# Graph network, two layers: source factor gathers written out, and layer 1's normalisation moved from VectorE to ScalarE

## The edit

In the preparation the 196 indirect gathers of the source factor are written out, read their indices from `src` and write into `a_src` directly, without the two small copies per seven gathers. In layer 1's edge stage the edge's vector comes by two transfers straight into the order that the products need, in six buffers, instead of one transfer and three VectorE copies. x1 is formed by ScalarE as y * ra + off, with off = -mean * ra by one small VectorE instruction; that step stands in ScalarE's list behind the copy of the message's scalars and ahead of the copy of the transposed x1. VectorE's list begins with `norm`, and y has three buffers.

```diff
 # preparation, GpSimd
-                def gather(q):
-                    pool.tensor_copy(idx[:, q.h, :], k["src"][:, bass.ds(q.g * AT, AT)]).then_inc(s_idx, 1)
-                    pool.wait_ge(s_idx, q.g + 1)
...
-                    for j in range(AT):
-                        at = bass.IndirectOffsetOnAxis(ap=idx[:, q.h, j:j + 1], axis=0)
-                        pool.indirect_dma_start(got[:, q.h, j:j + 1], None, t["node_vec1"], at).then_inc(s_got[q.h], 16)
-                def keep(q):
-                    pool.wait_ge(s_got[q.h], (q.u + 1) * 16 * AT)
-                    pool.tensor_copy(k["a_src"][:, bass.ds(q.g * AT, AT)], got[:, q.h, :]).then_inc(s_kept, 1)
-                passes(pool, TILES // AT, [(1, gather), (0, keep)])
+                for j in range(TILES):
+                    h, u = j // AT % 2, j // AT // 2
+                    if j % AT == 0 and u > 0:
+                        pool.wait_ge(s_got[h], u * 16 * AT)
+                    at = bass.IndirectOffsetOnAxis(ap=k["src"][:, j:j + 1], axis=0)
+                    pool.indirect_dma_start(k["a_src"][:, j:j + 1], None, t["node_vec1"], at).then_inc(s_got[h], 16)
 # layer 1 edges, SyncE
-                    for name, to in (("edge_attr_4", e4), ("edge_attr_64", e64)):
+                    for name, to, c0, n in (("edge_attr_4", ye[:, q.h6, :, 0:4], 0, 4), ("edge_attr_4", ye[:, q.h6, :, 4:6], 1, 2),
+                                            ("edge_attr_64", e64[:, q.h, :, :], 0, 64)):
 # layer 1 edges, ScalarE
+                def norm(q):
+                    act.wait_ge(s["off"], q.g + 1)
...
+                    for j in range(2):
+                        for of, c0, n in ((0, S * j, S), (S, 2 * S + VC * j, VC)):
+                            ins = act.activation(x1[:, q.h, c0:c0 + n], y[:, q.h3, j, of:of + n], ACT.Identity,
+                                                 bias=off[:, q.h, j:j + 1], scale=ra[:, q.h, j:j + 1])
+                    ins.then_inc(s["x1"], 1)
                 passes(act, PAIRS, [(6, sources), (1, targets), (1, weights), (2, edges_turned), (-1, summed), (0, mid_turned), (2, network),
-                                    (0, scalars_out), (2, turned), (0, equal)], 5)
+                                    (0, scalars_out), (2, norm), (2, turned), (0, equal)], 5)
 # layer 1 edges, VectorE
 def norm(q):
-                    for j in range(2):
-                        for of, c0, n in ((0, S * j, S), (S, 2 * S + VC * j, VC)):
-                            ins = dve.tensor_scalar(x1[:, q.h, c0:c0 + n], y[:, q.h, j, of:of + n], mv[:, q.h, j, 0:1],
-                                                    ra[:, j:j + 1], ALU.subtract, ALU.mult)
-                    ins.then_inc(s["x1"], 1)
+                    dve.scalar_tensor_tensor(off[:, q.h, :], mv[:, q.h, :, 0], -1.0, ra[:, q.h, :], ALU.mult,
+                                             ALU.mult).then_inc(s["off"], 1)
-                def attributes(q):
-                    dve.wait_ge(s[f"ein{q.h}"], (q.u + 1) * 32 + 32 * last(q))
-                    dve.tensor_copy(ye[:, q.h, :, 0:3], e4[:, q.h, :, 1:4])
-                    dve.tensor_copy(ye[:, q.h, :, 3:5], e4[:, q.h, :, 1:3])
-                    dve.tensor_copy(ye[:, q.h, :, 5:6], e4[:, q.h, :, 0:1]).then_inc(s["ye"], 1)
-                passes(dve, PAIRS, [(1, attributes), (1, product), (2, norm), (4, layer0), (0, vectors_out)])
+                passes(dve, PAIRS, [(2, norm), (1, product), (4, layer0), (0, vectors_out)])
```

More of the change, by code:

```diff
@@ L154, in prepare @@
         below = sb("below", [P, 3, P])
-        idx = sb("a_idx", [P, 2, AT], I32)
-        got = sb("a_got", [P, 2, AT])
         earlier = sb("earlier", [P, PAIRS, 3])
@@ L160, in prepare @@
         s_idf, s_turned, s_ids_up = sem("s_idf"), sem("s_turned"), sem("s_ids_up")
-        s_src, s_idx, s_kept, s_passed = sem("s_src"), sem("s_idx"), sem("s_kept"), sem("s_passed")
+        s_src, s_passed = sem("s_src"), sem("s_passed")
         s_got = [sem("s_got0"), sem("s_got1")]
@@ L272, in _ @@
                 pool.iota(count_i[:, :], pattern=[[0, 1]], base=SPARE, channel_multiplier=1).then_inc(s_const, 1)
-                def gather(q):
-                    pool.tensor_copy(idx[:, q.h, :], k["src"][:, bass.ds(q.g * AT, AT)]).then_inc(s_idx, 1)
-                    pool.wait_ge(s_idx, q.g + 1)
-                    if not (isinstance(q.g, int) and q.g < 2):
-                        pool.wait_ge(s_kept, q.g - 1)
-                    pool.sem_inc(s_passed, 1)
-                    for j in range(AT):
-                        at = bass.IndirectOffsetOnAxis(ap=idx[:, q.h, j:j + 1], axis=0)
-                        pool.indirect_dma_start(got[:, q.h, j:j + 1], None, t["node_vec1"], at).then_inc(s_got[q.h], 16)
-                def keep(q):
-                    pool.wait_ge(s_got[q.h], (q.u + 1) * 16 * AT)
-                    pool.tensor_copy(k["a_src"][:, bass.ds(q.g * AT, AT)], got[:, q.h, :]).then_inc(s_kept, 1)
-                pool.wait_ge(s_src, 1)
-                passes(pool, TILES // AT, [(1, gather), (0, keep)])
+                pool.wait_ge(s_src, 1)
+                for j in range(TILES):
[4 more added lines that the diff above has]
+                    pool.indirect_dma_start(k["a_src"][:, j:j + 1], None, t["node_vec1"], at).then_inc(s_got[h], 16)
+                for h in range(2):
+                    pool.wait_ge(s_got[h], 16 * (TILES // 2))
             @block.tensor
@@ L809, in edges1 @@
         half = sb("g_half", [P, 4])
-        e4 = sb("g_e4", [P, 2, 2, 4])
         e64 = sb("g_e64", [P, 2, 2, 64])
-        ye = sb("g_ye", [P, 2, 2, 6])
+        ye = sb("g_ye", [P, 6, 2, 6])
         al = sb("g_al", [P, 2])
-        y = sb("g_y", [P, 2, 2, FEAT])
+        y = sb("g_y", [P, 3, 2, FEAT])
         stats = sb("g_stats", [P, 2, 6])
@@ L818, in edges1 @@
         rstd = sb("g_rstd", [P, 2, 2])
-        ra = sb("g_ra", [P, 2])
+        ra = sb("g_ra", [P, 2, 2])
+        off = sb("g_off", [P, 2, 2])
         x1 = sb("g_x1", [P, 2, 2 * FEAT])
@@ L845, in edges1 @@
         sump3 = sump[:, 0:2 * AGG1].rearrange("p (j n) -> p j n", j=2)
-        names = ("passed half a2 idx in0 in1 yin0 yin1 ein0 ein1 pad al y st mv var rstd ra x1 ye xTp eTp xT eT f h1p h1 wp wa wb m0 m1 "
+        names = ("passed half a2 idx in0 in1 yin0 yin1 ein0 ein1 pad al y st mv var rstd ra off x1 xTp eTp xT eT f h1p h1 wp wa wb m0 m1 "
                  "dot dots m2 ca cc m3 midTp mid3Tp midT mid3T msgp msgs msg qy eqs sump total0 rows sc0 sc1").split()
@@ L872, in load_edges @@
                     if not first(q, 2):
-                        sp.wait_ge(s["ye"], q.g - 1)
                         sp.wait_ge(s["eTp"], q.g - 1)
@@ L876, in load_edges @@
                         sp.wait_ge(s["pad"], 1)
-                    for name, to in (("edge_attr_4", e4), ("edge_attr_64", e64)):
+                    for name, to, c0, n in (("edge_attr_4", ye[:, q.h6, :, 0:4], 0, 4), ("edge_attr_4", ye[:, q.h6, :, 4:6], 1, 2),
+                                            ("edge_attr_64", e64[:, q.h, :, :], 0, 64)):
                         if last(q):
                             e = 2 * (PAIRS - 1) * P
-                            sp.dma_start(to[:, q.h, 0, :], t[name][e:e + P, :]).then_inc(s[f"ein{q.h}"], 16)
-                            sp.dma_start(to[0:TAIL, q.h, 1, :], t[name][e + P:EDGES, :]).then_inc(s[f"ein{q.h}"], 16)
-                        else:
-                            v = t[name][bass.ds(q.g * (2 * P), 2 * P), :].rearrange("(j p) c -> p j c", j=2)
-                            sp.dma_start(to[:, q.h, :, :], v).then_inc(s[f"ein{q.h}"], 16)
-                passes(sp, PAIRS, [(5, load), (3, load_edges)])
+                            sp.dma_start(to[:, 0, :], t[name][e:e + P, c0:c0 + n]).then_inc(s[f"ein{q.h}"], 16)
+                            sp.dma_start(to[0:TAIL, 1, :], t[name][e + P:EDGES, c0:c0 + n]).then_inc(s[f"ein{q.h}"], 16)
+                        else:
+                            v = t[name][bass.ds(q.g * (2 * P), 2 * P), c0:c0 + n].rearrange("(j p) c -> p j c", j=2)
+                            sp.dma_start(to, v).then_inc(s[f"ein{q.h}"], 16)
+                passes(sp, PAIRS, [(5, load), (3, load_edges)], 5)
             @block.gpsimd
@@ L907, in pad @@
                     if last(q):
-                        pool.wait_ge(s["ye"], q.g - 1)
-                        pool.memset(e4[:, q.h, 1, :], 0.0).then_inc(s["pad"], 1)
+                        pool.wait_ge(s["msg"], q.g - 5)
+                        pool.memset(ye[:, q.h6, 1, :], 0.0).then_inc(s["pad"], 1)
                 def root(q):
@@ L949, in turn_edges @@
                 def turn_edges(q):
-                    pe.wait_ge(s[f"ein{q.h}"], (q.u + 1) * 32 + 32 * last(q))
+                    pe.wait_ge(s[f"ein{q.h}"], (q.u + 1) * 48 + 48 * last(q))
                     if not first(q, 1):
@@ L1070, in equal @@
```

(38 more changed lines are left out.)

## The program it belongs to

```python
# layer 1; x is the normalised output of layer 0, a = node_vec1
s, v = x[:, :64], x[:, 64:].reshape(n, 32, 3)
h_s, h_v = s @ lin1_ws * a / 8, einsum('nci,cd->ndi', v, lin1_wv) * a / sqrt(32)
w1, w2, w3, w4, w5 = split(silu(edge_attr_64 @ fc_w1 / 8) @ fc_w2 / 8, [64, 128, 160, 192])
es, ev = h_s[src], h_v[src]
e0, e1 = edge_attr_4[:, :1], edge_attr_4[:, 1:4]
m_s1, m_s2 = w1 * es * e0, w4 * einsum('eci,ei->ec', ev, e1) / 3
m_v1, m_v2 = (w2 * es)[:, :, None] * e1[:, None, :], w3[:, :, None] * ev * e0[:, :, None]
m_v3 = w5[:, :, None] * cross(ev, e1[:, None, :]) / 2
agg = segment_sum([m_s1, m_s2, m_v1, m_v2, m_v3], dst)
x = layernorm(x + gated(x @ sc_w + agg @ lin2_w))
```

## The kernel as it stood

| what | us |
|---|---|
| median time | 2989.03 |
| profiled execution, its own time / its span | 2996.89 / 2995.1 |
| preparation: first and last source factor gather start | 15.8 / 288.3 |
| table cleared by the DMA queue, last issue | 211.7 |
| VectorE, TensorE and ScalarE busy between 230 and 292 us | 0 |
| layer 1 edges: first and last gather of rows start (98 pairs) | 984.4 / 1665.4 |
| in it, 1040 to 1712 us: busy PE / DVE / ACT / POOL | 563.31 / 595.66 / 314.40 / 531.98 |
| GpSimd per operation there: scatter / gather / power of two pairs | 1.616 / 1.010 / 1.049 |
| VectorE's four x1 instructions, one pair (1406.00) | 1.12 |
| VectorE's three copies of the edge's vector: mean of each | 0.185, 0.190, 0.171 |
| granted TensorE clock, 1040 to 1712 us | 0.99 |
| nodes: first load issued | 1728.8 |

### Profiler output for the unedited kernel

The page is one execution under the profiler, slowest core; times in us unless marked ns, Lnnn a source line. Parts: engine busy times, 40 slices in busy tenths (PEclk is TensorE's granted clock), DMA queues, the critical chain, the costliest instruction groups (busy, mean ns, idle before and its releaser), DMA issues. The chain is left out here.

```text
span 2995.1 us, 68851 instructions
## 1 busy us (share of the span) xinstructions
PE 2439.1 (81%) x14998; PEld 2030.7 (68%) x14998; DVE 2291.4 (77%) x9604; ACT 1788.1 (60%) x4904; POOL 2388.4 (80%) x2287
## 2 busy tenths in 40 slices
PE   2320888888886688888888579999999999999997
PEld 1110777767775477777777468888888888888886
DVE  7980455545553699999999469999999999999998
ACT  1210444444443344444444358888888888888888
POOL 6766677778886588888888478888888888888887
PEclk9999999999998799999999889999999999999999
DMA  5870678878886355554555466666666666666664
GB/s 210 352 314 4 156 190 196 199 185 202 200 200 164 70 86 83 84 85 82 86 84 84 42 180 219 217 221 218 219 216 218 216 221 220 218 217 217 218 218 162
DMA packets 401150, 521.96 MB, mean 174 GB/s; under 512 B 174667, under 2 KB 256849, under 8 KB 401105
## 3 DMA queue, kind: packets, MB, share of 16 engines
q1 hardware_dynamic: 317936, 453.21, 46.6%
q0 software_dynamic: 81536, 67.80, 16.8%
q10 hardware_dynamic: 1632, 0.46, 0.1%
HBM read 263.43 MB, written 257.40 MB: 174 GB/s over the span
## 5 line engine op out<-in xcount | busy, mean ns | idle before, releaser
L1364 PEld LDWEIGHTS pair<-n1w,n_x1T 128*128 128x128 f32 x2352 | 363.9, 191 | 72.5
L1364 PE MATMUL pair<-n1w,n_x1T 128*128 128x192 f32 (+2 forms) x2352 | 405.8, 322 | 0.0
L1422 ACT ACTIVATE n_x<-n_y,n_shift,n_rstd 128x160 f32<-128x160 f32 x784 | 344.0, 509 | 101.9 <-POOL n_shift L1313 101.8
L584 POOL DMA_INDIRECT d_agg<-total,rows x196 | 313.5, 1600 | 101.2 <-issue 47.7
L930 POOL DMA_INDIRECT d_agg<-g_total,g_rows x196 | 316.3, 1614 | 88.3 <-issue 68.7
L1364 PE MATMUL pair<-n0w,n_xT 128*128 128x160 f32 (+3 forms) x2352 | 367.6, 306 | 1.6 <-ACT n_xT L1413 1.6
L1311 POOL TENSOR_TENSOR n_rstd<-n_var,n_half 128x8 f32<-128x8 f32 (+1 forms) x199 | 323.9, 1628 | 40.0 <-DVE n_var L1463 37.8
L1431 ACT ACTIVATE n_res<-n_z,n_shift,n_rstd 128x160 f32<-128x160 f32 x784 | 346.5, 531 | 2.7 <-POOL n_shift L1313 2.7
L1364 PEld LDWEIGHTS pair<-n0w,n_xT 128*128 128x128 f32 x2352 | 330.1, 192 | 12.8 <-ACT n_xT L1413 2.4
L1326 POOL TENSOR_TENSOR n_b<-n_b,n_x 128x640 f32<-128x640 f32 x196 | 302.7, 1544 | 15.4
L1472 DVE SCALAR_TENSOR_TENSOR n_y<-pair,n_a,n_b 128x160 f32<-128x160 f32 x784 | 246.9, 378 | 72.7 <-PE pair L1364 67.0
(11 more groups left out here) (199 smaller groups left out, 6509.1 us busy)
## 6 DMA issues: line engine op xcount, KB each, us to landing
d_agg<-zero SPq DMA_DIRECT2D x196, 384.0 KB
n_s<-d_agg SPq DMA_DIRECT2D x196, 384.0 KB, 3.4
d_agg<-zero SPq DMA_DIRECT2D x98, 644.0 KB, 3.5
n_s<-d_agg SPq DMA_DIRECT2D x196, 322.0 KB, 3.3
n_x<-in_x SPq DMA_DIRECT2D x196, 320.0 KB, 3.0
out<-n_res SPq DMA_DIRECT2D x196, 320.0 KB, 2.2
d_ybase<-yb SPq DMA_DIRECT2D x98, 160.0 KB
g_yb<-d_ybase SPq DMA_DIRECT2D x98, 160.0 KB, 2.2
```

The lines of the kernel that those rows point to most:

```text
L584: pool.indirect_dma_start(t["agg0"], at, total[:, q.h, j, :], None, compute_op=ALU.add).then_inc(s[f"sc{q.h}"], 16)
L1364: return pe.matmul(o[:, d, c0:c0 + width], xTs[:, chunk * P:chunk * P + P], w[:, at:at + width], start=start, stop=stop, skip_group_check= ...
L1422: ins = act.activation(x1[:, q.h3, j, :], y[:, q.h, j, :], ACT.Identity, bias=shift[:, q.h, J + j:J + j + 1], scale=rstd[:, q.h, J + j:J + ...
```

## Timing with the edit

New time over old: 1.0524, so slower.

The changed kernel took 3149.27 us, the median of 4 runs (3140.34 to 3160.3); the ratio to the kernel before is 1.0524, 95% interval 1.0475 to 1.0574. The profiled execution took 3140.34 us, its span 3138.6 us.

What follows compares the result with a forecast made beforehand. The prediction took GpSimd to bound the preparation and a new loop through ScalarE and TensorE the layer 1 edges, about 8.4 us per pair: 2989 - 24 + 137 = 3102 us, 8 in 10 between 3050 and 3145.

Steps and rivals of the forecast that it cites:

- The step that failed: Layer 1 edges: ScalarE's new order closes a loop, net 1.3 to 1.5 us per pair, 97 times: +137 us.
- Four activations at 1.4 us: Layer 1 edges, ScalarE forming x1: estimated 1.4 us for 64 and 96 columns, as four of 160 took 1.66 us.
- the way out that the prediction named: Layer 1 edges: activations pipeline far better, TensorE has more slack, GpSimd still sets 7.0 us; 2965 us; faster by over 0.5%: 0.09.
- The preparation, -24 us: Source gathers on GpSimd: without copies only 0.30 us gaps stay, 27 times 0.86 us plus the last copy, -24 us.
- Little from VectorE's relief in the layer 1 edges: Layer 1 edges: VectorE loses about 2 us per pair, but GpSimd's full sum, about 7.0 us, stays; frees almost nothing.
- No term for the third transfer of edge attributes: Layer 1 edges: the third edge transfer adds small packets, but they are prefetched, so nothing was added to the sum.
- The transposes start 1.7 us later: Layer 1 edges, TensorE: transposes wait for scalars and activations, delaying copy and linear product 1.7 us; a 0.39 us wait goes.

## Looking back

### Why the prediction was right on the direction and short on the size

- **Main cause: the place of the x1 step in ScalarE's list.** The four activations that form x1 stand behind the copy of the message's scalars, which waits for TensorE's output matmuls; TensorE's next step needs x1. So each pass is the sum around a loop: output matmuls, scalars 0.32 us, activations 1.49 us, transposes, copy 0.48 us, linear product, and the rest of TensorE's list. TensorE idled 1.79 us per pass for x1. A pass took 8.2 us at full clock, where it had taken 7.02 us. Of the 143.5 us by which the profiled execution grew, this loop is 103 and the lower clock behind its idle time 62; the preparation gives back 20, the unchanged layer 0 edges happened to take 4 less, and 3 more came between the last gather and the end. The proof is in orders alone: with the activations ahead of the scalars the ratio to the kernel before fell from 1.0524 to 1.0191, and with VectorE's products ahead of its norm step as well to 0.9949, with all work unchanged.
- **The step that failed: the loop was priced at +1.3 to 1.5 us per pair, +137 us in all, with no term for TensorE's clock. It measured 1.70 us per pair, +165 us.** Two errors stand against each other here. The loop itself was over-priced, 8.2 us against "about 8.4" per pass: with the clock held up the stage cost 103 us more than before, not 137. What was missing is the clock: after the new idle time of 1.8 us the grant fell in 30 of 78 passes, which then took 9.8 us, and between 1100 and 1600 us it averaged 0.92, where it had been 1.00. With transposes of no use in the gap it went back to 1.00, all passes took 8.2 or 8.3 us, and the stage became 62 us shorter. That the forecast missed by only 47 us is in part luck, as the 34 us too much for the loop hid half of the clock's 62. The time, 3149 us, lies 4 us above the range, which ended at 3145 us.
- **The Trainium skill** ("TensorE: Matmul & The Clock Gate", section "What's actually happening") states that TensorE's clock has two levels, 1.2 and 2.4 GHz, chosen by how busy the engine has lately been. The rows agree: 0.55 on the mean between 1405.7 and 1409.5 us behind an idle stretch, and 1.00 with the gap filled.
- **Four activations at 1.4 us**: they took 1.49 us. An activation of 64 columns took 434 ns and one of 96 took 454 ns. So the way out that the prediction named, activations that pipeline far better and more slack in TensorE's list, with 2965 us, did not come about.
- **The preparation, -24 us, as only gaps of 0.30 us are left between the gathers**: over-priced, it gave 19.8 us. The copies and their waits went, but the gathers written out started 1.30 us apart on the mean and not 1.25, and one had an idle time of 3.46 us ahead of it. That the layer 1 edges began 24.2 us earlier is chance: the other 4.4 us are the unchanged layer 0 edges, which varied between 680 and 697 us from profile to profile.
- **Little from VectorE's relief in the layer 1 edges, as GpSimd fills its time**: right. With x1 back on VectorE and the three copies still saved, VectorE was busy 435 us of 500 instead of 461, and the period was 7.08 us instead of 7.02. The relief itself was overstated, about 2 us per pair: by its busy time per pair VectorE was relieved by about 0.9 us with both lists reordered (391 us in 500 at a period of 7.11 us, before 461 at 7.02) and 1.2 us in the changed kernel. Nothing in the sum hung on it.
- **No term for the third transfer of edge attributes**: right within that 0.06 us per pair, about 6 us in all, from which whatever the three saved copies gave is already taken off. VectorE did wait at times for a transfer of edge attributes in the changed kernel, 22.7 us in 400 with a longest of 2.4 us, but off the longest loop.
- **The transposes start 1.7 us later, and only TensorE's wait of 0.39 us for the message goes in return**: near. That gives 7.02 + 1.7 - 0.4 = 8.3 us, and 8.2 us was measured at full clock; the wait for the message is gone. The prediction looked at one loop only. It did not see that VectorE's norm step, put at the head of its list, closed a second one from GpSimd's power: hidden behind the first, with the first opened it held every second pass at 8.4 to 8.6 us. With the products put ahead of that step alone, the first loop still closed, the ratio stayed at 1.0522.

### What to carry to other kernels

On engines that work in order, moving work to an idle engine asks where in its list it stands: trace the loop through the semaphores once around, and put the step in the engine's idle time ahead of its wait, not behind it. An experiment that only reorders adds no work, and two loops may have to be opened before the second one's price is seen at all. Idle time newly made on TensorE may cost more than itself, since the clock can fall behind it, as it did here for 62 us more; price it once at each level.

### What the runs showed of the hardware

- TensorE with 12 useless transposes more per pair made the kernel 74 us faster: the granted clock went from 0.92 to 1.00 in the layer 1 edges. The engine's speed there depended on its being busy, not on the work being of use.
- The gap of 0.30 us ahead of each indirect transfer of GpSimd is the same in a loop and written out, and the same with indices read from a column of the table of all sources as from a small copy of it.
- Four activations with a scale and an offset per partition on 64 and 96 columns take nearly as long as four of 160 at the start of the nodes: 1.49 against 1.66 us. Twice the columns, 640 against 320, cost 0.17 us there.
